# VectorE's work within a feed-forward tile dealt out between the products of its eight chunks

**Trace summary.** One profiled execution on the slowest core, in us unless ns is written; L12 is line 12 of the kernel. 1 busy time (PEld: TensorE's weight loads), 2 busy tenths in 40 slices (PEclk: granted clock), 3 DMA queues, 4 the chain that ended last, 5 costly groups with the idle time before them and its releaser, 6 DMA issues.

```text
span 2098.5 us, 43480 instructions; the slowest of 8 cores (2081.9 to 2098.5 us)
## 1 busy us (share of the span) xinstructions
PE 1855.4 (88%) x15364; PEld 1000.3 (48%) x15364; DVE 1405.8 (67%) x1991; ACT 998.8 (48%) x1156; POOL 839.9 (40%) x614
## 2 busy tenths in 40 slices
PE   4889998788998999988899966799999999999997
PEld 2334443355555666655566644244444444444443
DVE  6657774787787888877788874455566655555553
ACT  3155564376776787777777755122222222212221
POOL 4435543674575777787767584000000000000000
PEclk9899999699999999999999988799999999999999
DMA  8489887544444252525252521232222222222111
GB/s 265 156 251 283 268 228 206 147 124 150 125 133 141 70 155 69 156 78 146 76 148 79 121 72 39 60 61 51 51 59 57 55 61 51 62 60 51 36 36 50
DMA packets 186522, 235.38 MB, mean 112 GB/s; under 512 B 127294, under 2 KB 149438, under 8 KB 177982
## 3 DMA queue, kind: packets, MB, share of 16 engines
q1 hardware_dynamic: 162236, 129.83, 22.7%
q10 hardware_dynamic: 13824, 67.12, 10.3%
q0 software_dynamic: 10256, 35.66, 6.4%
HBM read 175.70 MB, written 33.78 MB: 100 GB/s over the span
## 4 chain that ended last, share of the span: by engine, by line
PE 57%; DVE 12%; DVEq 9%; DMA 7%; issue 7%; ACT 4%; ACTq 2%; POOLq 1%; POOL 1%; SPq 1%
PE lp L1535 12%; PE dp L1549 11%; PE kqp L1301 6%; PE mp L1389 6%; DVE pm L1085 6%; PE ob L1476 4%; PE vp L1315 4%; PE st L1430 4%; PE st L1441 3%; PE ob L1485 3%; PE cp L1520 3%; ACT pT L888 2%; DVEq L1180 2%; DMA wsg<-wdt 2%; DVEq L1154 1%
## 5 line engine op out<-in xcount | busy, mean ns | idle before, releaser
L888 ACT ACTIVATE pT<-st 128x1024 bf16<-128x1024 f32 x512 | 504.7, 1022 | 216.8 <-PE st L1441 163.6
L1085 DVE TENSOR_REDUCE pm<-mp 128x2 f32<-128x1024 f32 (+2 forms) x384 | 438.4, 1142 | 101.0 <-PE mp L1389 62.2
L1389 PE MATMUL mp<-kS,qS 64*128 64x512 bf16 (+3 forms) x1280 | 307.4, 359 | 75.8 <-DVE pm L1085 62.8
L916 ACT ACTIVATE sgb<-lp,sgu 128x512 f32<-128x512 f32 x128 | 87.9, 687 | 477.6 <-PE lp L1535 474.8
L1090 DVE TENSOR_REDUCE pm<-mp 128x1 f32<-128x512 f32 (+1 forms) x384 | 261.8, 682 | 74.0 <-PE mp L1389 36.3
L1430 PE MATMUL st<-fold,steps_s 64*128 64x512 bf16 (+1 forms) x1152 | 247.1, 372 | 45.7 <-ACT pT L888 28.4
L1535 PE MATMUL lp<-wgS,xqT 128*128 128x512 fp8e4 x1024 | 244.7, 382 | 36.7 <-DVE hbuf L1221 30.1
L735 POOL TENSOR_SCALAR rs<-mv 128x1 f32<-128x1 f32 x32 | 6.9, 217 | 641.8 <-DVE mv L1155 641.8
L1221 DVE SCALAR_TENSOR_TENSOR hbuf<-lp,sgu,sgb 128x512 f32<-128x512 f32 x128 | 95.7, 749 | 249.8 <-PE lp L1535 249.5
L1441 PE MATMUL st<-qS,kS 64*128 64x256 bf16 (+1 forms) x2304 | 246.1, 267 | 0.3 <-issue 0.3
L1535 PE MATMUL lp<-wuS,xqT 128*128 128x512 fp8e4 x1024 | 243.8, 381 | 0.0
(11 more groups left out here) (141 smaller groups left out, 2599.4 us busy)
## 6 DMA issues: line engine op xcount, KB each, us to landing
wsg<-wdt ACTq DMA_DIRECT2D x64, 512.0 KB, 4.0
xin<-x SPq DMA_DIRECT2D x32, 512.0 KB, 9.2
wab<-wgt ACTq DMA_DIRECT2D x16, 1024.0 KB, 8.7
wab<-wut ACTq DMA_DIRECT2D x16, 1024.0 KB, 7.3
wst<-wgt POOLq DMA_DIRECT2D x32, 512.0 KB, 4.5
wst<-wut POOLq DMA_DIRECT2D x32, 512.0 KB, 4.5
kt<-ro SPq DMA_DIRECT2D x32, 256.0 KB, 6.1
vt<-vst SPq DMA_DIRECT2D x8, 1024.0 KB, 7.2
```

Of the source, the lines that this page charges most:

```text
L888: e.activation(pT[:, pb:pb + 1024], st[:, pa:pa + 1024], AF.Exp, scale=0.125).then_inc(s_exp, 1)
L1085: e.reduce_max(bass.AP(pm, po, [[64, 128], [8, 2]]), bass.AP(mp, 0, [[1536, 128], [512, 2], [1, wid]]), axis=AX).then_inc(v_mx, 1)
L1389: i = e.matmul(mp[:, o:o + w], qS[b][lo:hi, s * 128:(s + 1) * 128], kS[b][lo:hi, ko:ko + w], start=(hf == 0 or half == 1), stop=(not tail) ...
```

**Starting point.**

- time, median of 3 runs: 2109.1 us (2103.92 to 2110.22)
- the profiled execution's own time: 2100.06 us
- its span on the slowest core, number 6: 2098.5 us (the cores: 2081.9 to 2098.5)
- mean granted TensorE clock of that core: 0.966
- busy over the span: PE, DVE, ACT, POOL: 88%, 67%, 48%, 40%
- 1476 to 1572 us: PE, DVE, ACT busy: 92.15, 56.29, 20.34 of 96 us, granted clock 1.00

**Task.**

```python
def _act_quant(x):
    scale = 127.0 / jnp.clip(jnp.max(jnp.abs(x), axis=-1, keepdims=True), 1e-05)
    xq = jnp.clip(jnp.round(x * scale), -128.0, 127.0) / scale
    return x + jax.lax.stop_gradient(xq - x)

def _bitlinear(x, w):              # w: ternary, times one scale
    return jnp.einsum('bsi,oi->bso', _act_quant(x), _weight_quant(w))

def reference(x, wqkv, wo, w_gate, w_up, w_down):     # x (4, 4096, 1024)
    x = x + _layernorm(attn(_layernorm(x), wqkv, wo))  # 16 heads, causal, rope
    z = _layernorm(x)
    gate = jax.nn.silu(_bitlinear(z, w_gate))          # 1024 -> 4096
    up = _bitlinear(z, w_up)
    return x + _layernorm(_bitlinear(gate * up, w_down))  # 4096 -> 1024
```

**Change tried.** VectorE's program alone changes, and in it only the order. `front2` gives up its statistics (`front2_stats`), `front3` its quantization (`front3_quant`), and the pieces stand between other chunks than before:

| after chunk | before | after |
|---|---|---|
| 0 | front1 | front1 |
| 1 | front2 with statistics | front2 |
| 2 | last1 | front2_stats |
| 3 | h_max(0), front3 with quantization | last1 |
| 4 | last2 | last2 |
| 5 | | h_max(0) |
| 6 | | front3 |
| 7 | h_max(1), h_quant | front3_quant, h_max(1), h_quant |

```diff
             e.tensor_add(x1, x1, xr[:, (j % 2) * 1024:(j % 2 + 1) * 1024]
                          ).then_inc(v_x1, 1)
-            e.drain()
-            stats_of(x1b, o, bs2, mv2, v_mv2)
+
+        def front2_stats(j):
+            e.drain()
+            stats_of(x1b, (j % 4) * 1024, bs2, mv2, v_mv2)
 
         def front3(j):
             o = (j % 4) * 1024
-            s0 = (j % 2) * 2
             e.wait_ge(g_r2, j + 1)
             e.tensor_scalar(zb[:], x1b[:, o:o + 1024], mv2[:, 0:1],
                             rs2[:, 0:1], ALU.subtract, ALU.mult)
             e.drain()
             e.reduce_max(qs[:, 0:1], zb[:], axis=AX,
                          apply_absolute_value=True)
+
+        def front3_quant(j):
+            s0 = (j % 2) * 2
             e.drain()
             e.tensor_scalar(qs[:, 1:2], qs[:, 0:1], 1e-5, None, ALU.max)
...
         front1(0)
         front2(0)
+        front2_stats(0)
         front3(0)
+        front3_quant(0)
         for i in range(16):
             j, k = i + 1, i - 2
             h_chunk(i, 0)
@@
             if j < 16:
                 front2(j)
             h_chunk(i, 2)
+            if j < 16:
+                front2_stats(j)
+            h_chunk(i, 3)
             if k >= 0:
                 last1(k)
-            h_chunk(i, 3)
-            h_max(0)
-            if j < 16:
-                front3(j)
             h_chunk(i, 4)
             if k >= 0:
                 last2(k)
-            for c in range(5, 8):
-                h_chunk(i, c)
+            h_chunk(i, 5)
+            h_max(0)
+            h_chunk(i, 6)
+            if j < 16:
+                front3(j)
+            h_chunk(i, 7)
+            if j < 16:
+                front3_quant(j)
             h_max(1)
             h_quant(i)
```

**Estimate beforehand.** TensorE was taken to set the end in the feed-forward part. Terms of -30.1 us (hbuf waits), +3.8 us (new wait) and +1 us (clock) gave -25 us, so 2084 us, range 2074 to 2094.

**Outcome.** Faster: a run takes 1.3% less time than it did.

The kernel after takes 2079.3 us (median, 2077.35 to 2080.66) beside 2106.5 us for the kernel before (median of four runs: the three above and one more, 2102.82 us). The ratio is 0.9874 (95% interval 0.9858 to 0.9891): by this ratio 26.5 us faster, with 23 to 30 us in the interval.

A forecast was written before the change was run, and what follows sets the result against it.

The forecast's parts named there:

- no gap hold more work than a chunk's products take: VectorE's pieces between chunks in the feed-forward part: 2.3, 2.1 and 2.4 us, each with its 0.75 us product under a chunk's time.
- nearly all of the 30.1 us of waiting for hbuf goes: TensorE's gate products in the feed-forward part: splitting VectorE's 6.7 us piece removes nearly all 30.1 us of waits.
- late xq makes TensorE wait some 3.8 us at tile 1: Between tiles 0 and 1: work moved behind chunk 7 delays xq by some 10 us, a new wait of about 3.8 us.
- perhaps 1 us of lowered clock: TensorE at tile 1, with the new wait for late xq: perhaps 1 us lost to a lowered clock.
- the 4.8 us of waiting for outb before the last down product stay: TensorE before the last down product: the wait for outb, 4.8 us, was to stay unchanged.
- The feared case, a lower clock without the pauses: TensorE without pauses gets a lower clock for part of the stage, losing some 35 us, ending at 2119; called unlikely, slower 0.02.

**Why the prediction was right, and which of its terms were mis-sized.**

**The main cause.** Before the change VectorE did 6.7 us of work (the maximum over the first half of `hbuf`, then layer norm, row maximum and quantization of the next tile's rows) in one piece between its products of chunks 3 and 4. Its timeline before the change, with the products of chunks 0, 3 and 4 and the start of the piece:

```profile
1752.10 0.75 DVE L1221 SCALAR_TENSOR_TENSOR hbuf<-lp,sgu,sgb 128x512 f32<-128x512 f32 x1 [11.02 <-PE lp L1535]
...
1763.04 0.75 DVE L1221 SCALAR_TENSOR_TENSOR hbuf<-lp,sgu,sgb 128x512 f32<-128x512 f32 x1
1763.88 2.29 DVE L1229 TENSOR_REDUCE hs<-hbuf 128x1 f32<-128x2048 f32 x1
...
1770.58 0.75 DVE L1221 SCALAR_TENSOR_TENSOR hbuf<-lp,sgu,sgb 128x512 f32<-128x512 f32 x1
```

At TensorE's pace four chunks take 13.8 us; here the products of chunks 0 and 4 start 18.48 us apart. With two halves of `lp`, TensorE may run one chunk ahead; this piece used that up and 2 us more. Once in every tile but the last the gate products of chunk 6 stood and waited for `hbuf`. In this tile VectorE's product of chunk 4 started 4.7 us later than it could have, in most tiles 4.3 us; 4.1 us of the 4.3 is this piece, and 0.2 us was left over from the work behind chunks 1 and 2. In the steady tiles this is the whole gain: the stretch from the first to the last down product holds 13 such waits and fell from 671.5 to 643.8 us, 27.7 us or 2.13 us a wait. With only the half maximum (2.29 us) taken out of that piece, or only the quantization (2.4 us), the same stretch took 643.9 and 643.8 us. Both runs take the suspected cause away by different means, and both give all of it back. With the other two moves undone instead (the statistics behind chunk 1 and the last layer norm behind chunk 2 again, the long piece still split) it stayed at 643.8 us, so they add nothing. That is why the cause is called shown.

The prediction asked for more than was needed: that no gap hold more work than a chunk's products take, 3.45 us. With the half maximum alone moved, gaps of 4.3 and 4.5 us remained and TensorE did not wait in the steady tiles. What counts is how late the product starts that TensorE waits for, and splitting the long piece once was enough.

**Predicted: nearly all of the 30.1 us of waiting for hbuf goes.** Right: none is left. The term was too small, though. The trace shows 30.1 us of idle time, and the loss was nearer 33. TensorE's timeline of the kernel before, at one of the waits, shows it:

```profile
1765.58 1.89 PE L1535 MATMUL lp<-wgS,xqT 128*128 128x512 fp8e4 x8
1767.30 1.89 PE L1535 MATMUL lp<-wuS,xqT 128*128 128x512 fp8e4 x8
```

Eight products that nothing holds up start 1.73 us after the eight before them, while a group's row lasts 1.89 us: its last 0.16 us runs under the next group. The group behind the wait started at 1771.47, 4.17 us after 1767.30, with 2.28 us shown as idle. The loss is 4.17 - 1.73 = 2.44 us, the idle time and those 0.16 us of lost overlap. (This tile, the one that the prediction read, has the longest of the 13 steady waits; most are 1.93 us, a loss of 2.09 us.) With 17 waits that is 30.1 + 2.7 = 32.8 us. The page "TensorE: Matmul & The Clock Gate" of the Trainium skill, section "Step-by-step: what each phase is for", describes such an overlap: the drain of one product runs under the filling of the next, which a product that stands alone can't have. The trace agrees with that, by 0.16 us a wait; it does not show which part of a product the 0.16 us are.

**Predicted: late xq makes TensorE wait some 3.8 us at tile 1, with perhaps 1 us of lowered clock.** The wait is there, 3.4 us, a little shorter: `xq` was ready 3.4 to 3.6 us behind tile 0's last product, as forecast, but its transposed copy landed after 3.1 us and not 3.7. The 3.7 us had been the midpoint of two copies; over all 16 of the kernel before the median is 3.1 us (3.0 to 4.6). Only tile 0 pays it, since 3.45 us of attention-output products stand between its gate and up products and those of tile 1, where later tiles have a down product of 13.8 us besides. The clock's share was mis-sized. TensorE's timeline of the kernel after at that place:

```profile
1380.06 3.57 PE L1546 MATMUL lp<-wgS,xqT 128*128 128x512 fp8e4 x8 [3.38 <-DMA xqT<-xq_s]
1383.43 3.18 PE L1546 MATMUL lp<-wuS,xqT 128*128 128x512 fp8e4 x8
1386.44 1.89 PE L1546 MATMUL lp<-wgS,xqT 128*128 128x512 fp8e4 x8
```

Sixteen products took 6.38 us (1380.06 to 1386.44) where 3.45 is usual. Windows of the same kernel around it (the clock is the last figure but two):

```profile
1355.00:1373.00 18.00, 18.00 (x85) 8.17 (x84) 10.48 (x12) 3.51 (x6) 0.77 (x2) 1.00 0.14 44
1380.00:1386.40 6.40, 6.34 (x16) 2.27 (x17) 2.92 (x6) 5.21 (x5) 0.00 (x0) 0.53 0.48 90
1386.40:1389.90 3.50, 3.50 (x18) 1.55 (x16) 2.16 (x4) 0.69 (x1) 0.57 (x2) 1.00 0.75 141
```

Behind the pause the granted clock was 0.53, nearly the lower level of 1.2 GHz, and in the 3.5 us behind it 1.00 again: 2.9 us lost instead of 1. But the kernel before lost clock in tile 0 as well, behind its first wait for `hbuf`:

```profile
1359.63 3.03 PE L1535 MATMUL lp<-wgS,xqT 128*128 128x512 fp8e4 x8 [2.05 <-DVE hbuf L1221]
1362.45 2.48 PE L1535 MATMUL lp<-wuS,xqT 128*128 128x512 fp8e4 x8
1364.76 1.89 PE L1535 MATMUL lp<-wgS,xqT 128*128 128x512 fp8e4 x8
```

That is 5.13 us where 3.45 is usual, with a granted clock of 0.67 from 1359.6 to 1364.8 us: 1.7 us lost, which the prediction never set against its own 1 us. On these two cores tiles 0 and 1 together come out even: before they held 4.5 us of waiting for `hbuf` (four waits), 0.6 us of lost overlap and 1.7 us of clock, 6.8 us; after they hold 3.4 + 0.2 + 2.9 = 6.5 us. The difference of 0.3 us is what the stretch itself shows (68.43 and 68.11 us). With the next tile's front done three chunks earlier in tile 0 alone, and all else as in the kernel after, the wait went and the feed-forward part shortened by 5.5 us (4.4 us between cores with little lost clock, 5.7 us between the others), so this term is shown by a run as well.

**Predicted: the 4.8 us of waiting for outb before the last down product stay.** Right: 4.8 us in every kernel here.

**The sum.** The prediction had -30.1 + 3.8 + 1 = -25 us. The terms as measured on the two profiled cores are -32.8 (waits), +3.5 (the new wait), +2.9 - 1.7 (clock), together -28.1, and the feed-forward part of these two cores differs by -28.0. The waits were undersized by 2.7 us. The rest came out at 4.7 us beside the forecast 3.8 + 1 = 4.8, and that was luck: nearly 2 us too little for the clock behind the new wait and the 1.7 us overlooked in the kernel before cancel. The time itself fell by 26.5 us (23 to 30). The scatter of the attention part lies between the two; it was left open.

**The feared case, a lower clock without the pauses (35 us for which the prediction gave no working),** did not come. From 1400 to 2030 us the granted clock of the kernel after was 1.00 on all eight cores, with TensorE busy for at least 629.3 of the 630 us. The pauses rather than their absence cost clock. On four of the eight cores before, the stretch from the first to the last down product was 1.7 us longer than on the others (673.2 against 671.5 us), so there the gain was 29.4 us. On each of the four the products behind one of the 2 us waits show it; on core 1:

```profile
1951.81 2.39 PE L1535 MATMUL lp<-wgS,xqT 128*128 128x512 fp8e4 x8 [2.12 <-DVE hbuf L1221]
1954.00 3.12 PE L1535 MATMUL lp<-wuS,xqT 128*128 128x512 fp8e4 x8
```

The granted clock was 0.68 from 1951.8 to 1957.2 us. Without the waits all eight cores agree on that stretch within 0.01 us. The same page of the Trainium skill, section "What's actually happening", has TensorE's clock at 1.2 GHz by default and at 2.4 GHz once activity releases it. Here the granted 0.53 behind the 3.4 us wait agrees.

**What to carry to other kernels.**

With two halves of a buffer between TensorE and VectorE, the length of VectorE's other work in one gap is not the limit. The limit is how late the product behind it starts, against the earliest start that TensorE's own pace allows. Here it may be late by 2.2 us: a chunk's 3.45 us less the product's own 0.75 us and some 0.5 us for silu and signals. The runs bear this out. In the kernel before, chunk 4's product was 4.66 us late in the tile shown (18.48 - 13.82) and TensorE lost 2.44 us; in most tiles it was 4.31 us late and TensorE lost 2.09 us. That leaves 2.22 us free both times. With the half maximum alone moved it was mostly 1.9 us late, at no cost. In two tiles of that run's core 4 it was 2.3 us late; in one of them TensorE's next group started 1.79 instead of 1.73 us behind the one before (VectorE's product, then TensorE's two groups):

```profile
1741.47 0.75 DVE L1221 SCALAR_TENSOR_TENSOR hbuf<-lp,sgu,sgb 128x512 f32<-128x512 f32 x1
...
1740.58 1.89 PE L1536 MATMUL lp<-wuS,xqT 128*128 128x512 fp8e4 x8
1742.37 1.89 PE L1536 MATMUL lp<-wgS,xqT 128*128 128x512 fp8e4 x8
```

So find the one product whose end releases TensorE late, read by how much (2.1 us in most tiles here), and take at least that much out of the work ahead of it; gaps of 4.3 to 4.6 us elsewhere cost nothing. Before moving a piece later, look at the tile with the least work behind it, here tile 0 without a down product, for what the piece feeds. And price a pause by the distance between the starts of the products around it, since the idle time shown is less than the loss.

**What the runs showed of the hardware that was not expected.**

- A pause of about 2 us was sometimes followed by a stretch of lowered clock and mostly not. In the kernel before it was on five of eight cores in tile 0 (1.7 us lost on core 6), and on four at one of the 13 waits of the steady tiles, on all four the one near 1952 to 1955 us. The wait that ended at 1771.47 us on core 6 was followed by a group of the usual 1.89 us. The pause of 3.4 us in the kernel after was followed by a slow stretch on all eight cores: 2.9 us lost on core 4, and 1.7 us on core 0, where sixteen products took 5.14 us (1363.57 to 1368.71). What decides between these was not settled.
- Products of 512 columns in a steady stream start 3.45 / 16 = 0.216 us apart, in fp8 and bf16 alike, with weights loaded for each.
